# A two-layer graph network block: rectified sums from PSUM on VectorE beside a scaled x, and reordered ScalarE and GpSimd queues

## The edit

VectorE takes max(sum, 0) + x from PSUM in one operation, where x has been multiplied by row_sum ahead; the result is row_sum times what it was, the epsilon of the normalisation is multiplied by row_sum squared, and GpSimd divides x again at the end of its queue. Splits of units 2, 3 and 4 move behind the copies `feat_hi`, and all later ones move in the queue with them. Transposes, two fillers and small operations of the first stage move too; `ps_root` and `ps_bias1` move to bank 4. At the end two wide operations replace eight small ones, and the four stores are shared out as three on SyncE's queue and one on ScalarE's.

```diff
@@ SyncE: stores
-            for k, t, parts in ((1, 0, NG // 2), (0, 0, ADDS)):
-                sp.wait_ge(part_done[k][t], parts)
-                sp.dma_start(out_rows[t][:, halves[k]], ...)
+            # (k, t) in the order (0, 0), (1, 0), (0, 1), each after its part_done
@@ GpSimd
-            pool.wait_ge(poly_lo_done, NT)
+            pool.wait_ge(r_wt_done, 1)
...
+            pool.wait_ge(x1_positive_done, NT)
+            for t in range(NT):
+                nc.gpsimd.tensor_scalar(x_sb[:, t, :], x_sb[:, t, :], r_inv[:, t:t + 1], None,
+                                        ALU.mult).then_inc(x1_done, 1)
@@ ScalarE
-            for c in range(DT - 1):
-                split_hi(1, c)
+            split_hi(1, 0)
             act.wait_ge(counted, ET)
             nc.scalar.activation(count_b[:, 0, :], ps_count[0][:, 0:N], ACT.Copy).then_inc(count_done[0], 1)
+            for c in range(1, DT - 1):
+                split_hi(1, c)
...
+            act.wait_ge(s_done, NT)
+            for t in range(NT):
+                nc.scalar.activation(x_sb[:, t, :], x_sb[:, t, :], ACT.Copy,
+                                     scale=row_sum[:, t:t + 1]).then_inc(x_scaled, 1)
             q_hi(1)
+            # root_eye here, ahead of split_hi(2, 0..1)
             for c in range(2):
                 split_hi(2, c)
-            # root_eye here
-            for c in range(2, DT):
-                split_hi(2, c)
-            for t in range(NT):
-                act.wait_ge(bq_ps_done, t + 1)
-                nc.scalar.activation(ps_bq[t][:], ps_bq[t][:], ACT.Relu,
-                                     scale=r_inv[:, t:t + 1]).then_inc(relu_done, 1)
-            # root_bc and bias1 here
             # the two Squares
-            # the two h1_hi
+            # h1_hi(0), root_bc, h1_hi(1), bias1
             # z_first seeds
-            for c in range(DT):
-                split_hi(3, c)
             for c in range(DT):
                 act.wait_ge(agg_ps_done, c + 1)
                 nc.scalar.activation(feat_hi[:, c, :], ps_agg[c][:, 0:N], ACT.Copy).then_inc(agg_hi_done, 1)
-            for c in range(DT):
-                split_hi(4, c)
+            for c in range(2, DT):
+                split_hi(2, c)
+            split_hi(3, 0)
             for j in range(HT):
                 # z_hi(j)
-                u = 5 + (j - 1) // 2
-                if j >= 1 and u < UNITS:
-                    for c in range(DT // 2):
-                        split_hi(u, (j - 1) % 2 * (DT // 2) + c)
+                chunk = 3 * DT + 1 + 2 * j
+                for k in range(chunk, min(chunk + 2, UNITS * DT)):
+                    split_hi(k // DT, k % DT)
@@ VectorE
             def x1_sum(t):
-                dve.wait_ge(relu_done, t + 1)
-                ... in0=ps_bq[t][:], scalar=1.0, in1=x_sb[:, t, :], op0=ALU.mult, op1=ALU.add
+                dve.wait_ge(bq_ps_done, t + 1)
+                dve.wait_ge(x_scaled, t + 1)
+                ... in0=ps_bq[t][:], scalar=0.0, in1=x_sb[:, t, :], op0=ALU.max, op1=ALU.add
...
-            for t in range(NT):
-                finished(1, t)
+            # ps_out[1] = factor * ps_out[1] (128x512), then
+            # work[:, :, halves[1]] = ps_out[1] + x_sb[:, :, halves[1]] (128x512)
@@ TensorE
-                if q in (15, 19):
+                if q in (11, 15):
                     # transposes of h0
-                if q == 29:
-                    # two fillers into ps_srs (moved behind the products of L821 and L825)
...
-            # ps_root in two products, then the transpose for ps_bias1
+            # the transpose for ps_bias1, then ps_root in one product
```

## What the kernel has to compute

```python
h = jnp.maximum(_layernorm(x, axis=-1), 0.0)
x = x + _L0_gnn_ref(h, ...)      # relu(sum_i dw[i] * A^i (h @ W + b)), A = adj / row_sum
h = jnp.maximum(_layernorm(x, axis=-1), 0.0)
x = x + _L1_gnn_ref(h, ...)      # z = relu(conv(h, W1, b1)); conv(z, W2, b2), groups of 64 over their norm
```

## Where the time went without the edit

| | |
|---|---|
| median of 3 runs | 92.86 us (92.66 to 94.12) |
| profiled execution | 92.64 us, span 90.7 us |
| TensorE matmul busy | 79.3 us (88%) |
| ScalarE busy | 50.5 us (56%) |
| GpSimd busy | 48.0 us (53%) |
| VectorE busy | 47.3 us (52%) |
| granted TensorE clock, mean | 0.976 |
| chain that ended last, by engine | PE 70%, ACT 11%, DVE 11%, DMA 2%, issue 2% |

### Profiler output for the unedited kernel

How to read it: one execution, slowest core, us unless ns; L and a number is a source line. 1 busy time by engine, 2 the same in 40 slices (tenths; PEclk the granted TensorE clock), 3 DMA queues, 4 the chain that set the end, 5 groups by cost and what they waited for, 6 DMA issues and landing times.

```text
span 90.7 us, 1564 instructions
## 1 busy us (share of the span) xinstructions
PE 79.3 (88%) x542; PEld 67.5 (74%) x542; DVE 47.3 (52%) x117; ACT 50.5 (56%) x116; POOL 48.0 (53%) x50
## 2 busy tenths in 40 slices
PE   5989999999999592999999999999999999999000
PEld 3657985465578381999999999999999999998000
DVE  5799975899275970764431344313442111116990
ACT  2389745869399889995653366520154101145570
POOL 6000690299564599999999999999300000000030
PEclk9999999999999999999999999999999999999955
DMA  1789902997079802938365000000000000000015
GB/s 20 125 335 403 382 23 42 346 395 268 0 192 399 329 12 46 379 57 321 129 246 217 0 0 7 0 0 0 0 0 7 0 0 0 0 0 0 0 45 187
DMA packets 6374, 11.14 MB, mean 123 GB/s; under 512 B 720, under 2 KB 1248, under 8 KB 6368
## 3 DMA queue, kind: packets, MB, share of 16 engines
q1 hardware_dynamic: 5792, 10.77, 33.9%
q10 hardware_dynamic: 576, 0.28, 1.1%
HBM read 10.53 MB, written 0.52 MB: 122 GB/s over the span
## 4 chain that ended last, share of the span: by engine, by line
PE 70%; ACT 11%; DVE 11%; DMA 2%; issue 2%; DVEq 0%; ACTq 0%
PE bank L761 58%; PE bank L792 5%; DVE raw L551 5%; ACT wt_hi L359 5%; PE bank L841 3%; DMA edge_i<-in_dst 2%; PE bank L958 2%; DVE work L744 2%; DVE bank L644 2%; ACT bank L442 1%; PE bank L807 1%; ACT bank L461 1%; ACT temp L450 1%; DVE z_sb L703 1%; ACT node_hi L393 1%
## 5 line engine op out<-in xcount | busy, mean ns | idle before, releaser
L315 POOL TENSOR_TENSOR wt_lo<-raw,wt_hi 128x512 fp32r<-128x512 f32 x32 | 40.2, 1290 | 5.6 <-DVE poly_lo L581 4.1
L690 DVE SCALAR_TENSOR_TENSOR z_lo<-bank,z_hi 128x256 fp32r<-128x256 f32 x16 | 6.8, 424 | 27.0 <-ACT z_hi L478 26.9
L478 ACT ACTIVATE z_hi<-bank 128x256 fp32r<-128x256 f32 x16 | 6.1, 384 | 23.3 <-PE bank L761 23.2
L359 ACT ACTIVATE wt_hi<-raw 128x512 fp32r<-128x512 f32 x32 | 18.1, 625 | 1.3 <-DMA raw<-in_L_gnn_W 1.3
L761 PE MATMUL bank<-feat_hi,wt_hi 128*128 128x256 f32 x64 | 16.1, 284 | 1.7 <-ACT feat_hi L469 1.7
L761 PE MATMUL bank<-feat_hi,wt_lo 128*128 128x256 f32 x64 | 16.0, 283 | 0.0
L761 PE MATMUL bank<-wt_hi,z_lo 128*128 128x256 f32 (+1 forms) x48 | 15.4, 320 | 0.0
L761 PE MATMUL bank<-wt_hi,z_hi 128*128 128x256 f32 (+1 forms) x48 | 15.3, 319 | 0.0
L761 PE MATMUL bank<-wt_lo,z_hi 128*128 128x256 f32 (+1 forms) x48 | 15.2, 317 | 0.0
L761 PEld LDWEIGHTS bank<-feat_hi,wt_hi 128*128 128x128 f32 x64 | 12.2, 191 | 1.9 <-issue 1.9
L347 POOL TENSOR_TENSOR work<-temp,x_sb 128x256 f32<-128x256 f32 x1 | 0.7, 725 | 22.7 <-ACT temp L511 22.7
(11 more groups left out here) (125 smaller groups left out, 111.1 us busy)
## 6 DMA issues: line engine op xcount, KB each, us to landing
raw<-in_L_gnn_W SPq DMA_DIRECT2D x9, 1024.0 KB, 5.8
x_sb<-in_x SPq DMA_DIRECT2D x2, 256.0 KB, 3.9
z_sb<-in_L_gnn_b SPq DMA_DIRECT2D x1, 256.0 KB, 5.2
bias<-in_L_gnn_b SPq DMA_DIRECT2D x1, 256.0 KB, 7.2
out<-work SPq DMA_DIRECT2D x2, 128.0 KB, 1.7
out<-work ACTq DMA_DIRECT2D x2, 128.0 KB, 1.9
edge_i<-in_src SPq DMA_DIRECT2D x1, 17.0 KB, 1.6
edge_i<-in_dst ACTq DMA_DIRECT2D x1, 17.0 KB, 2.0
```

Source lines behind the costliest of these rows:

```text
L315: nc.gpsimd.tensor_tensor(wt_lo[:, slot[u], c, :], raw[:, u % RAW, c, :], wt_hi[:, slot[u], c, :].bitcast(F32), ALU.subtract).then_inc(lo_ ...
L359: nc.scalar.activation(wt_hi[:, slot[u], c, :], raw[:, u % RAW, c, :], ACT.Copy).then_inc(hi_done[u], 1)
L478: nc.scalar.activation(z_hi[:, j % ZR, :], ps_z[j % ZR][:, 0:N], ACT.Relu).then_inc(z_hi_done, 1)
L690: nc.vector.scalar_tensor_tensor(out=z_lo[:, j % ZR, :], in0=ps_z[j % ZR][:, 0:N], scalar=0.0, in1=z_hi[:, j % ZR, :].bitcast(F32), op0=AL ...
```

## Forecast, written ahead of the run

TensorE's 45.78 us stretch L761, starting at 36.12, sets the end, so gains lie mainly ahead of it: 92.86 - 3.4 (second normalisation) - 0.4 (first stage) + 0.3 (wait for low parts) = 89.4 us, range 88.5 to 90.9.

## On the chip

The edit saved 3.0% of the run time.

The kernel after takes 90.0 us (89.96 to 90.13, four runs) against 92.87 us; the ratio is 0.970, with a 95% interval of 0.968 to 0.972. It lies inside the range that was given, 0.6 us above the likeliest case.

What follows compares the result with a forecast made beforehand.

Steps and rivals of the forecast that it cites:

- the range that was given: Whole kernel: forecast time between 88.5 and 90.9 us.
- the likeliest case: Whole kernel: 89.4 us, from 92.86 us before; chance 0.89 of being faster by over 2%.
- the path through the second normalisation: Ahead of TensorE's long stretch: earlier addition and feat_hi ahead of four splits start that stretch 3.4 us earlier, near 32.7.
- the addition following the sums at once: VectorE, sums for t=0 ready at about 26.52: addition no longer waits until 28.28, so it starts 1.7 us earlier.
- The two scalings of x: ScalarE: they fall into time in which it waited for TensorE.
- the four weight splits behind the copies feat_hi: ScalarE's queue, 33.60 to 35.71: with these splits behind it, feat_hi starts at 32.2 instead of 35.71.
- The first stage: Counting, and copy of the counts: two fillers taken out and the copy put ahead of two splits give about 0.4 us.
- The low parts on GpSimd: GpSimd resumes after feat_hi, near 34.0; unit 3 ends near 41.6 against a wish at 41.4, a 0.3 us wait.
- The way to the other side: TensorE's units: late splits starve it at several, giving back 2.5 us, and the time stays at 92.0 us.
- the tail: Kernel end: two wide VectorE operations for eight small save about 0.3 us, but three stores queue on SyncE; counted zero.

## Looking back

### Why the prediction was right, and where it was 0.6 us off

The main cause of the gain: ScalarE works through one queue in order, and in two places of it work stood ahead of what TensorE's long stretch of hidden and projecting products waits for. Two weight splits that were not due yet and a Relu, now part of VectorE's addition, held that addition, which opens the second normalisation; four more splits held the copies feat_hi of the aggregated features. Both places were cleared. The stretch began 3.75 us earlier, at 32.37 instead of 36.12 us (0.39 of it from an earlier first stage), and that carried the time from 92.87 to 90.0 us.

Point by point:

- The prediction took 3.4 us from the path through the second normalisation, in two parts. The first was the addition following the sums at once, 1.7 us. In the traces the addition came 2.11 us earlier, of which 0.39 is the earlier first stage. With the Relu and two splits put back, it came 1.66 us later (counted from the start of the polynomial, since the first stage differs a little from profile to profile), and the kernel took 91.34 us. The two scalings of x cost nothing, as forecast: behind them ScalarE still waited 0.36 us for TensorE.
- The second part was the four weight splits behind the copies feat_hi instead of ahead of them. Put back alone, they stood in the chain with 2.11 us, TensorE's stretch began 2.05 us later, counted in the same way, and the kernel took 91.76 us; 1.7 us of the delay stays in the time, since the wait named below goes. The two parts together gave 3.75 less 0.39, 3.36 us, against the 3.4 forecast. Put back one at a time they cost 0.35 us more than that, 1.66 and 2.05, so they do not simply add up: with the four splits put back they follow ScalarE's seeds, the two operations that write the bias term into the banks of the first hidden products, and ScalarE stood for 0.38 us ahead of those.
- The first stage was given 0.4 us, for two fillers taken out of the counting and the copy of the counts moved ahead of two splits; it began its polynomial 0.39 earlier. With these two moves undone the way from the transposes to the polynomial took 9.46 us instead of 9.18, and the kernel took 90.29 us. So some 0.3 us is shown for them; the rest may be the difference between single profiles.
- The low parts on GpSimd were to make TensorE wait 0.3 us at hidden(4), the first group of products that needs unit 3, since six of them start only once ScalarE has made the copies feat_hi. The prediction's own figures, 41.6 against 41.4, give 0.2 us. The low parts ended at 41.23 and TensorE began at 41.27, 0.27 late; the whole stretch was 0.35 longer. With one split moved ahead it was 45.77 us long against 46.13, and 45.78 in the kernel before. The way to the other side, splits that starve TensorE at several units for 2.5 us, did not come: behind hidden(4) the stretch is one piece of 37.23 us.
- The step that failed is the tail, the time from TensorE's last product to the end, which was counted as zero: about 0.3 us saved by two wide operations in place of eight small ones, against three stores queued on SyncE. It cost 0.40 us, 7.27 against 6.87. The saving shrank to 0.09 us: the two wide operations take 0.70 and 0.69 us where eight took 1.63, but the last addition also waits for eight scalings of ScalarE, which end 3.94 us after TensorE's last product in both kernels, so it came at 3.97 instead of 4.06. And the loss was not where it was looked for. Sharing the stores out again, two and two, ended the issues 0.46 us earlier and left the tail at 7.23 us. What had been lost is a store that went ahead: before, four small operations finished a quarter of the output, and its store was issued 3.40 us after the last product; the wide operations finish two quarters together, and no store is issued before 3.97. So four stores of 128 KB instead of three are left to be written in one piece at about 340 GB/s, and one of them is 0.39 us (an estimate from that rate). With the whole tail put back the tail was 6.89 us and the kernel took 89.85 us, too little below 90.0 for the times alone to show it.

The Trainium skill says on the page "DMA: Bandwidth & Descriptors", in the section "Issuing engines are not separate DMA queues", that transfers started by several engines run on the same 16 DMA engines and interleave, so that starting them from several saves only the time of issuing. The trace agrees: 0.46 us less issuing, 0.04 us less tail.

Of the 0.6 us, then, the tail is 0.40 and the start and the wait are 0.1. The rest lies outside the span: in every run on record the kernel before spends 1.86 to 2.17 us there, and the kernel after and its six variants 2.21 to 2.34. These 0.2 us stay when the tail or the two early moves are put back; their cause is open. The three make slightly more than 0.6, as they come from single profiles and the 0.6 from medians.

### What to carry to other kernels

In an in-order queue, look at what stands ahead of the operation that the bottleneck waits for, and move work that is not due yet behind it; then count when that work is due, as the prediction did with the weights of hidden(4). A group that ends the chain can share its end with another engine's: check that engine before crediting a saving. At the end of a kernel, look at how much is still to be written when the last results are ready: here one store of four that could leave early was worth 0.4 us, and two wide operations, though shorter than eight small ones, made the tail longer.

### What the runs showed that was not expected

Four stores of 128 KB were written at some 340 GB/s in one piece, so that the start and the size of that piece, and not the last issue, set the end.

The same 22 counting products took 2.84 us in the profile of one kernel and 3.48 in that of another whose code is the same up to there, and all later work moved by 0.40 us. The granted clock is 1.00 there in both. The cause is open.

In the kernel after, ScalarE stood for 0.35 us ("issue" in its chain at 30.66) ahead of the seeds. The timeline names ScalarE's own copy of the bias, which the change had moved to just ahead of them:

```profile
31.01 0.88 ACT L473 ACTIVATE bank<-root_bc,bias 128x256 f32<-128x256 f32 x2 [0.42 <-ACT bias L468]
```

It cost nothing here. With one split moved ahead the seeds followed that copy after 0.11 us (30.99 to 31.10), and TensorE's long stretch began no earlier, 15.50 us after the polynomial against 15.51. Why the seeds wait there in some kernels and not in others is open.
